# A decoder layer on one core: all heads' maxima in one transposition and one transfer, in a new order of steps

**Profile.** One profiled execution on the slowest core, in us unless ns is written; L12 is line 12 of the kernel. 1 busy time (PEld: TensorE's weight loads), 2 busy tenths in 40 slices (PEclk: granted clock), 3 DMA queues, 4 the chain that ended last, 5 costly groups with the idle time before them and its releaser, 6 DMA issues.

```text
span 321.1 us, 8430 instructions
## 1 busy us (share of the span) xinstructions
PE 284.7 (89%) x2991; PEld 204.0 (64%) x2991; DVE 218.1 (68%) x582; ACT 179.1 (56%) x388; POOL 118.0 (37%) x167
## 2 busy tenths in 40 slices
PE   8797789999999999989989998499999998988782
PEld 4454466657767767767767765256566766977671
DVE  5504942673795795795795798727888464599985
ACT  1532836567767767767767774645445865431330
POOL 7433242033253253253253685600010000288762
PEclk9999966999999999999999999959999999999998
DMA  7528600089396295198280323210232221123211
GB/s 246 203 66 305 215 13 1 3 240 242 74 306 140 54 311 140 53 303 230 70 231 19 91 79 90 76 51 24 77 100 83 84 68 50 35 59 89 59 44 45
DMA packets 27738, 37.47 MB, mean 117 GB/s; under 512 B 3441, under 2 KB 23345, under 8 KB 27697
## 3 DMA queue, kind: packets, MB, share of 16 engines
q1 hardware_dynamic: 26290, 33.95, 35.7%
q0 software_dynamic: 1152, 2.75, 2.9%
q10 hardware_dynamic: 256, 0.23, 0.3%
HBM read 20.54 MB, written 11.73 MB: 100 GB/s over the span
## 4 chain that ended last, share of the span: by engine, by line
PE 41%; DVE 22%; issue 21%; POOL 10%; ACT 2%; DMA 2%; SPq 1%; POOLq 0%; DVEq 0%; ACTq 0%
DVE mx L1073 7%; PE ppv L629 4%; PE ps L642 4%; PE pa L501 3%; PE pu L606 3%; PE pu L738 3%; DVE wex_l L1305 3%; PE pa L552 2%; PE pa L540 2%; POOL grouped L1406 2%; PE pa L578 2%; PE pu L785 2%; PE pu L615 2%; PE pd L805 2%; DMA values_in<-in_w_v 2%
## 5 line engine op out<-in xcount | busy, mean ns | idle before, releaser
L1073 DVE TENSOR_REDUCE mx<-pu 112x1 f32<-112x375 f32 x112 | 56.6, 540 | 6.9 <-PE pu L606 6.7
L901 ACT ACTIVATE pr<-ps 125x448 f32<-125x448 f32 x96 | 47.5, 543 | 10.0 <-PE ps L642 7.6
L606 PE MATMUL pu<-kp,qp 128*112 128x375 f16 x112 | 33.3, 344 | 7.4 <-DVE mx L1073 5.2
L642 PE MATMUL ps<-qp,kp 128*125 128x224 f16 x192 | 32.3, 279 | 2.3 <-ACT pr L901 1.9
L1346 POOL TENSOR_SCALAR kf<-kf 128x512 f32<-128x512 f32 x16 | 17.5, 1092 | 32.1 <-ACT kf L852 31.4
L642 PEld LDWEIGHTS ps<-qp,kp 128*125 128x125 f16 x192 | 20.9, 142 | 11.3 <-ACT pr L901 6.2
L606 PEld LDWEIGHTS pu<-kp,qp 128*112 128x112 f16 x112 | 13.6, 128 | 21.8 <-DVE mx L1073 15.8
L629 PE MATMUL ppv<-pr,vx 125*17 125x112 f32 x768 | 25.9, 264 | 0.0
L1394 POOL TENSOR_TENSOR hd_l<-hd,hd_h 128x224 f16<-128x224 f32 x16 | 10.3, 655 | 42.2 <-ACT hd_h L944 41.9
L1366 POOL TENSOR_TENSOR kc_l<-kc,kc_h 128x750 f16<-128x750 f32 x8 | 12.5, 1558 | 35.7 <-ACT kc_h L845 35.6
L629 PEld LDWEIGHTS ppv<-pr,vx 125*17 125x17 f32 x768 | 16.2, 97 | 6.7 <-issue 2.4
(11 more groups left out here) (220 smaller groups left out, 719.0 us busy)
## 6 DMA issues: line engine op xcount, KB each, us to landing
grouped<-zero SPq DMA_DIRECT2D x9, 768.0 KB, 9.8
wex<-in_w_experts SPq DMA_DIRECT2D x8, 768.0 KB, 6.7
vx<-in_ctx_rows SPq DMA_DIRECT2D x8, 408.0 KB, 3.3
kc<-in_ctx_cols SPq DMA_DIRECT2D x8, 375.0 KB, 8.6
kp<-kc_h SPq DMA_DIRECT2D x64, 46.9 KB, 3.7
xb<-grouped SPq DMA_DIRECT2D x18, 128.0 KB, 2.1
grouped<-ys SPq DMA_DIRECT2D x18, 128.0 KB, 1.7
x_both_in<-in_x_both SPq DMA_DIRECT2D x8, 240.0 KB, 8.5
```

Of the source, the lines that this page charges most:

```text
L606: nc.tensor.matmul(max_banks(b)[h % 2][0:T, 0:S2], qp[:, p, h // 2, h % 2], kp[:, p, h // 2], start=True, stop=True).then_inc(max_mm.sem, 1)
L642: mm = nc.tensor.matmul(psc[u % 2][0:CH, n * 2 * T:(n + 1) * 2 * T], kp[:, p, 2 * q + n, c * CH:(c + 1) * CH], qp[:, p, 2 * q + n].rearran ...
L901: nc.scalar.activation(pr[:, u % NP], psc[u % 2][0:CH, 0:4 * T], ACT.Exp, scale=1.0 / 16.0).then_inc(p_ready.sem, 1)
L1073: nc.vector.tensor_reduce(mx[:, h:h + 1], max_banks(b)[h % 2][0:T, 0:S2], AX_X, ALU.max).then_inc(max_ready.sem, 1)
```

**Old kernel.**

| what | value |
|---|---|
| median of three runs | 321.3 us |
| the profiled execution | 323.05 us, span 321.1 us |
| TensorE busy | 284.7 us (89%) |
| VectorE busy | 218.1 us (68%) |
| ScalarE busy | 179.1 us (56%) |
| GpSimd busy | 118.0 us (37%) |
| chain that ended last | PE 41%, DVE 22%, issue 21%, POOL 10%, ACT 2%, DMA 2% |
| largest group of VectorE: maxima, line 1073 | 112 times, 56.6 us |
| largest group of ScalarE: exponentials, line 901 | 96 times, 47.5 us |

**Computes.**

```python
def split(y):                                   # first attention
    return y.reshape(B, L, H, dh).transpose(0, 2, 1, 3).reshape(B * H, L, dh)
q = feature_map(split(x @ Wq.T + bq), orf)
k = feature_map(split(x @ Wk.T + bk), orf)
...
out = out[..., :-1] / out[..., -1:]
...
energy = jnp.einsum('nqhd,nkhd->nhqk', q, k)    # second attention, 16 heads
energy = jnp.where(mask == 0, -jnp.inf, energy)
attn = jax.nn.softmax(energy / jnp.sqrt(jnp.float32(D_MODEL)), axis=-1)
out = jnp.einsum('nhqk,nkhd->nqhd', attn, v).reshape(N, Lq, N_HEADS * D_V)
return out @ fc_w.T + fc_b
...
scores, expert_idx = jax.lax.top_k(probs, TOP_K)  # eight experts, two for each token
h = jnp.einsum('nh,ehd->end', xt, up_proj)
hidden = jax.nn.silu(h[..., :D]) * h[..., D:]
out_e = jnp.einsum('end,edh->enh', hidden, down_proj)
...
x = _layernorm(x + attention(x)); x = _layernorm(x + cross(x, ctx)); x = _layernorm(x + experts(x))
```

**Modification.** The 16 transpositions of the negated maxima become one, of the whole 112x16 tile. ScalarE copies the result (16 partitions of 112 tokens) to a new tile `nmt`, and then issues, from its own queue, a transfer of `nmt` into partition 96 of `qp`; unit0 and unit1 wait for that transfer. The next batch's first maxima, and the first two expert blocks, wait only for the copy to `nmt`. The three lists of steps are new. In MAIN, T.normalize, T.turn and T.output stand behind B.shift; A.high and A.low stand further ahead. HEAD has one W among its first maxima where it had two, and another among the units; TAIL has both of its W behind the maxima, and A.low behind B.shift.

```diff
--- before.py
+++ after.py
@@ -63,44 +63,44 @@
 LOOPS = 4
 
 HEAD = """
-    A.qk A.v A.high A.low A.k_features A.q_features A.kv A.read A.normalize A.turn A.output A.apply A.pack A.high
-    A.low B.max0 B.max1 A.qk B.max2 B.max3 B.max4 B.max5 A.v B.max6 B.max7 W W A.k_features B.max8 B.max9
-    A.q_features B.max10 B.max11 B.max12 B.max13 B.max14 B.max15 A.kv B.shift A.read A.normalize B.unit0 B.unit1
-    A.turn B.unit2 A.high A.low A.output B.unit3 B.unit4 A.apply B.values0 B.unit5 B.values1 B.unit6 B.unit7
-    B.values2 B.unit8 B.unit9 A.pack B.values3 B.values4 B.unit10 B.unit11 C.router B.gather B.max0 B.max1 A.qk
-    B.max2 B.max3 A.v B.max4 B.values5 B.max5 C.earlier B.max6 B.max7 B.max8 B.max9 T.normalize B.max10 B.max11
-    A.k_features B.max12 B.max13 A.q_features B.max14 B.max15 A.kv B.shift A.read T.turn B.unit0 B.unit1 A.normalize
-    T.output A.turn B.unit2 B.unit3 A.output B.unit4 B.unit5 B.values0 T.apply A.apply B.values1 T.turn_x B.unit6
-    B.unit7 B.values2 B.unit8 B.unit9 A.pack T.logits C.route1 B.unit10 B.unit11 C.route2 B.gather A.high
+    A.high A.qk A.v A.low A.k_features A.q_features A.kv A.read A.normalize A.turn A.output A.apply A.pack B.max0
+    B.max1 W A.qk B.max2 B.max3 B.max4 B.max5 B.max6 B.max7 A.high B.max8 B.max9 A.v B.max10 B.max11 C.router
+    A.k_features B.max12 B.max13 A.q_features B.max14 B.max15 A.kv B.shift A.read A.low A.normalize B.unit0 B.unit1
+    A.turn B.unit2 B.unit3 A.output B.unit4 B.unit5 B.values0 B.unit6 B.values1 B.unit7 B.values2 B.unit8 B.unit9
+    A.apply A.pack B.values3 B.values4 B.unit10 B.unit11 B.gather B.max0 B.max1 A.qk B.max2 B.values5 B.max3 B.max4
+    B.max5 T.normalize B.max6 B.max7 A.high A.v B.max8 A.low C.earlier B.max9 B.max10 A.k_features B.max11 B.max12
+    B.max13 A.q_features B.max14 B.max15 A.kv B.shift T.turn A.read T.output A.normalize B.unit0 B.unit1 B.unit2
+    A.turn B.unit3 T.apply T.turn_x A.output A.apply W B.unit4 B.unit5 B.values0 B.values1 B.unit6 B.values2 B.unit7
+    B.unit8 T.logits B.unit9 A.pack C.route1 B.unit10 B.unit11 B.values3 C.route2 B.gather B.max0 B.max1 C.route3
+    C.route4 C.route5 C.route6
 """
 MAIN = """
-    B.values3 B.max0 B.max1 B.values4 C.route3 C.route4 C.route5 C.route6 C.route7 B.values5 B.max2 B.max3 A.qk
-    B.max4 C.rank B.max5 B.max6 C.place A.v B.max7 B.max8 W A.low A.k_features B.max9 B.max10 A.q_features B.max11
-    B.max12 T.normalize B.max13 A.kv B.max14 T.turn B.max15 A.read B.shift A.normalize T.output A.turn B.unit0
-    B.unit1 A.output B.unit2 B.unit3 T.apply B.values0 B.unit4 B.unit5 B.values1 B.unit6 A.apply B.unit7 T.turn_x
-    B.values2 B.unit8 B.unit9 A.pack B.unit10 T.logits B.unit11 C.route1 C.route2 B.gather A.high
+    B.values4 B.values5 A.high B.max2 B.max3 A.qk A.low B.max4 C.route7 B.max5 B.max6 A.v B.max7 B.max8 W
+    A.k_features C.rank B.max9 B.max10 A.q_features C.place B.max11 B.max12 A.kv B.max13 B.max14 B.max15 A.read
+    B.shift T.normalize A.normalize T.turn A.turn T.output B.unit0 B.unit1 A.output B.unit2 B.unit3 B.values0
+    B.unit4 B.unit5 B.values1 T.apply A.apply B.unit6 B.unit7 T.turn_x B.values2 B.unit8 B.unit9 A.pack T.logits
+    B.unit10 B.values3 B.unit11 C.route1 C.route2 B.gather B.max0 B.max1 C.route3 C.route4 C.route5 C.route6
 """
 TAIL = """
-    B.values3 B.max0 B.max1 B.values4 B.values5 C.scatter C.route3 C.route4 C.scatter B.max2 C.scatter B.max3
-    C.route5 C.route6 C.route7 A.qk B.max4 C.rank C.place B.max5 A.v B.max6 T.normalize C.scatter W A.k_features
-    B.max7 B.max8 A.low T.turn T.output B.max9 A.q_features B.max10 B.max11 C.scatter A.kv T.apply B.max12 B.max13
-    T.turn_x A.read B.max14 B.max15 T.logits A.normalize C.route1 C.route2 A.turn C.scatter B.shift C.route3
-    C.route4 C.route5 C.route6 C.route7 C.rank C.place C.table A.output W B.unit0 B.unit1 B.unit2 B.unit3 B.values0
...
+    B.values4 C.scatter C.route7 B.values5 B.max2 B.max3 C.scatter A.qk B.max4 B.max5 C.scatter C.scatter C.scatter
+    C.rank C.place A.v B.max6 B.max7 A.high T.normalize A.k_features B.max8 B.max9 T.turn T.output B.max10 B.max11
+    T.apply A.q_features A.kv B.max12 T.turn_x B.max13 A.read B.max14 B.max15 A.normalize T.logits A.turn C.route1
+    C.route2 B.shift C.route3 A.low C.route4 C.route5 C.route6 C.route7 A.output C.scatter C.rank C.place C.table
+    A.apply W W B.unit0 B.unit1 B.unit2 B.unit3 B.values0 B.unit4 B.unit5 B.values1 B.unit6 B.unit7 B.values2
+    B.unit8 B.unit9 A.pack B.unit10 B.values3 B.unit11 S.turn_x B.values4 B.gather B.values5 B.max0 B.max1 S.turn_x
+    S.up S.turn_x S.up S.turn B.max2 S.turn_x S.up S.down B.max3 S.turn S.up S.turn S.turn_x S.down B.max4 B.max5
...
 """
 
 
@@ -223,6 +223,7 @@
         x1b = sb("x1b", [128, D])
         mx = sb("mx", [T, H])
         nm = sb("nm", [T, H], F16)
+        nmt = sb("nmt", [H, T], F16)
         NP = 4
         pr = sb("pr", [CH, NP, 4 * T])
         bo2 = sb("bo2", [128, QUADS, T])
@@ -311,6 +312,7 @@
 
         x_in, ctx_in = Landing(nc, ctx, "x_in"), Landing(nc, ctx, "ctx_in")
         spread_in = Landing(nc, ctx, "spread_in", 12)
+        nmrow_in = Landing(nc, ctx, "nmrow_in")
         v_in, mrow_in = Landing(nc, ctx, "v_in"), Landing(nc, ctx, "mrow_in")
         y_out = Landing(nc, ctx, "y_out")
         gathered, ys_out = Landing(nc, ctx, "gathered", 2), Landing(nc, ctx, "ys_out")
@@ -332,7 +334,7 @@
 
         kp_high, kp_low = count("kp_high"), count("kp_low")
         max_mm, max_ready = count("max_mm", H), count("max_ready", H)
-        nm_ready, nmt_mm, nmrow_ready = count("nm_ready"), count("nmt_mm", 2), count("nmrow_ready", 2)
+        nm_ready, nmt_mm, nmt_ready = count("nm_ready"), count("nmt_mm"), count("nmt_ready")
         s_mm, p_ready, pv_mm = count("s_mm", QUADS * NC), count("p_ready", QUADS * NC), count("pv_mm", QUADS * NC)
         bo2_ready, bot_mm = count("bo2_ready"), count("bot_mm")
         rdb_ready, bn_ready = count("rdb_ready"), count("bn_ready")
@@ -598,7 +600,7 @@
                         if b == 0:
                             pe.wait_ge(shift_row, 1)
                     if h < 2 and b < B - 1:
-                        pe.wait_ge(nmrow_ready.sem, nmrow_ready.back(b))
+                        pe.wait_ge(nmt_ready.sem, nmt_ready.back(b))
                     elif h < 2:
                         pe.wait_ge(p_ready.sem, p_ready.back(b))
                     else:
@@ -609,12 +611,8 @@
 
             def b_shift(b, p):
                 pe.wait_ge(nm_ready.sem, nm_ready.at(b))
-                for n in range(2):
-                    dst = max_banks(b)[n][:, 0:8 * T // 2].bitcast(F16)
-                    for h in range(8):
-                        mm = nc.tensor.transpose(dst[96:97, h * T:(h + 1) * T], nm[:, 8 * n + h:8 * n + h + 1],
-                                                 idh[0:T, 0:T], tile_position=(0, 96))
-                    mm.then_inc(nmt_mm.sem, 1)
+                dst = max_banks(b)[0][:, 0:T // 2].bitcast(F16)
+                nc.tensor.transpose(dst[0:H, 0:T], nm[:], idh[0:T, 0:T]).then_inc(nmt_mm.sem, 1)
 
             def values(b, p, u):
                 q, c = u // NC, u % NC
@@ -634,7 +632,7 @@
                 def step(b, p):
                     q, c = u // NC, u % NC
                     if u < 2:
-                        pe.wait_ge(nmrow_ready.sem, nmrow_ready.at(b))
+                        pe.wait_ge(nmrow_in.sem[p], nmrow_in.at(b, p))
                         pe.wait_ge(p_ready.sem, p_ready.back(b))
                     else:
                         pe.wait_ge(p_ready.sem, p_ready.at(b, u - 1))
@@ -729,7 +727,7 @@
                     pe.wait_ge(low_weights, E)
                 pe.wait_ge(xsl_ready.sem, xsl_ready.at(j))
                 if j < 2:
-                    pe.wait_ge(nmrow_ready.sem, nmrow_ready.at(B - 2, j + 1))
+                    pe.wait_ge(nmt_ready.sem, nmt_ready.at(B - 2))
                 else:
                     pe.wait_ge(hds_ready.sem, hds_ready.back(j, 2))
                 n = 0
@@ -885,11 +883,13 @@
                     nc.scalar.activation(qp[:, p, PAIRS // 2:PAIRS, h], src, ACT.Copy, scale=pick[:, h:h + 1]).then_inc(qp_ready.sem, 1)
 
             def b_shift(b, p):
-                for n in range(2):
-                    act.wait_ge(nmt_mm.sem, nmt_mm.at(b, n + 1))
-                    src = max_banks(b)[n][:, 0:8 * T // 2].bitcast(F16)
-                    nc.scalar.copy(qp[96:97, p, 4 * n:4 * n + 4].rearrange("p g h t -> p (g h t)"),
-                                   src[96:97, 0:8 * T]).then_inc(nmrow_ready.sem, 1)
+                act.wait_ge(nmt_mm.sem, nmt_mm.at(b))
+                if b:
+                    act.wait_ge(nmrow_in.sem[1 - p], nmrow_in.at(b - 1, 1 - p))
+                src = max_banks(b)[0][:, 0:T // 2].bitcast(F16)
+                nc.scalar.copy(nmt[:], src[0:H, 0:T]).then_inc(nmt_ready.sem, 1)
+                act.wait_ge(nmt_ready.sem, nmt_ready.at(b))
```

(18 more changed lines are left out.)

**Effect.** Run time went up by 4.4%.

The changed kernel is slower: 336.72 us in the median of four runs (333.6 to 341.8), against 322.35 us for the kernel before in the same comparison. The ratio is 1.044, with a 95% interval of 1.031 to 1.058. The profiled execution of the changed kernel has a span of 334.9 us against 321.1 us, 13.8 us more.

A forecast was written before the change was run, and what follows sets the result against it. The prediction took the steady loop as bound by a chain alternating between VectorE's maxima and TensorE, 24.1 us per batch. It summed 321.3 - 3.0 - 1.7 - 1.5 = 315.1 us and predicted 315.0 us, range 308.5 to 321.5 us.

The forecast's parts named there:

- The old path: Between negation and shifted scores: 16 transpositions at 0.90 us, two ScalarE copies at 1.70 us; shifted scores start after 2.58 us.
- the landing time of the transfer: Row's transfer into qp: lands after 1.9 us at best, 3.3 us in the middle; unit0 up to 1.4 us later.
- A smaller term: Before the row is sent: negation, transposition and copy together take an estimated 0.7 us.
- The way to a slower kernel: Row's transfer queues behind large loads and fills, landing after 6.4 us: 336 us; chance of slower 0.10.
- That sum: Slower case: unit0 about 4.5 us later in five loops, 0.9 us paid back each; 321.3 + 5 x 3.6 - 3.2 = 336 us.
- The net gain of 0.3 to 0.5 us per batch: Steady loop: transpositions and copies removed, second attention's steps filling most of the wait; 3 us over eight batches.
- filling TensorE's wait: Second attention's steps behind the maxima give TensorE work for most of the 2.6 to 4.0 us until the row lands.
- The gains of the new order at the ends: Head and tail: 1.7 us from a weight split leaving the maxima, 1.5 us from the keys' low half leaving the chain.
- One weight split fewer among the first maxima: Head: of two weight splits holding VectorE for 3.33 us, one leaves the maxima, worth 1.7 us.
- The keys' low half: Tail: GpSimd's low half of the keys, 1.51 us, leaves the chain.

**Why the prediction was wrong.**

**The main cause.** The kernel became slower because the row of negated maxima, now a transfer of 3.5 KB, has to pass through transfer engines at work on expert weights, fills and keys, and TensorE waits for it. It took 6.42, 4.68, 3.68 and 6.20 us from issue to landing in batches 1 to 4. With the expert weights and fills issued only behind the row, and the keys' copies thereby ahead of it, the same kernel took 322.36 us instead of 336.72 us, the row landed in 1.9 us in the median, and the same delay of loads left the old kernel at 322.57 us (321.33 us without it).

**The old path was read rightly.** The 16 transpositions of 0.95 us in all and the two copies of 1.70 us did lie between the maxima and the shifted scores, and they did shrink to 0.22 us and 0.24 us.

**The failed step was the landing time of the transfer.** The prediction took 1.9 us "at best and 3.3 us in the middle" from transfers into a neighbouring tile and let unit0 start "up to 1.4 us later than now". Measured, it started 4.9, 3.0, 2.0 and 4.5 us later in batches 1 to 4 (7.51 - 2.57, 5.77 - 2.81, 4.77 - 2.81 and 7.28 - 2.82). A smaller term was short too: negation, transposition and copy were estimated at 0.7 us, and the row was sent 1.04 us after the negation began. A median over a whole run mixes empty stretches and full ones. What counted was the traffic around the shift: 191 GB/s from the sending to the landing in batch 4, and 379 GB/s in the 6 us before the row was sent in batch 1. The trace of before showed the engines at work at its own shifts; these are the totals of 2.5 to 2.6 us behind the maxima of batches 1 to 4:

```profile
DMA packets 918, 1.02 MB, mean 393 GB/s; under 512 B 24, under 2 KB 900, under 8 KB 917
...
DMA packets 464, 0.30 MB, mean 121 GB/s; under 512 B 94, under 2 KB 454, under 8 KB 464
...
DMA packets 458, 0.36 MB, mean 143 GB/s; under 512 B 89, under 2 KB 426, under 8 KB 458
...
DMA packets 554, 0.73 MB, mean 293 GB/s; under 512 B 76, under 2 KB 443, under 8 KB 554
```

The two batches with the most traffic there are the two in which the row's transfer later took longest (6.42 and 6.20 us). GB/s alone do not rank the landings, though: beside 83 GB/s the row took 4.68 us, beside 114 GB/s 3.68 us.

**The way to a slower kernel was named, and held unlikely.** A landing of 6.4 us was put at 336 us, with a chance of 0.10 for the slower side; the measured time is 336.72 us. The mechanism is the one that was named, but that the two times agree so closely is luck. That sum took five batches with 4.5 us each. In truth four batches were late, by 14.3 us in all, and a second cost lay behind the wait, which the sum did not have: after the landings of 6.42, 4.68 and 6.20 us TensorE's granted clock (1.00 is 2.4 GHz) was 0.60 for 4.3 us, 0.51 for 2.9 us and 0.50 for 6.0 us, while it stayed at 1.00 behind the landing of 3.68 us and, in batches 2 to 4, in the run with the later loads. From batch 1 to batch 5 the changed kernel took 15.4 us more than that run (117.2 against 101.8 us). The later starts of the shifted scores account for 10.6 us of it (3.66 + 2.14 + 1.13 + 3.65); the other 4.8 us lie behind those starts, where the clock was low: 0.86, 1.35 and 2.50 us in the three batches with the lower clock and 0.06 us in the one without.

**The net gain of 0.3 to 0.5 us per batch does not exist even with a prompt row.** With the later loads a steady batch takes 24.3 us against 24.1 us before. The T steps of the second attention (output projection and layer norm) were counted as filling TensorE's wait. They are a chain of their own, in which TensorE waits for VectorE's reciprocals and products, and they put unit0 at 3.6 us after the negation instead of 2.8 us. From unit0 to the next negation the batch is only 0.6 us shorter (20.7 against 21.3 us). With the row copied as before, the kernel in the new order took 329.65 us, so the order costs about 8 us by itself. With the transfer in the old order the kernel took 339.4 us, so the transfer costs about 18 us by itself; both together cost 15.4 us (336.72 against 321.33 us). Whether the new order is worth having once the row comes promptly is not shown, as the transfer with the later loads was not tried in the old order.

**The gains of the new order at the ends.** One weight split fewer among the first maxima was put at 1.7 us. The first negation began at 45.4 us instead of 44.1 us, so nothing was gained there: the first split, now ahead of the third maximum, waited for weights that landed only at 29.8 us, and the granted clock was 0.69 from 37 to 44 us (0.92 before). At the negation of batch 1 the changed kernel was ahead, with 71.1 against 72.0 us, but the old kernel with the later loads, whose order of steps is that of before, was there at 69.3 us, so no gain is shown. The split that was moved among the units is not free either: in the run with the later loads, batch 1 to batch 2 took 28.8 us against 25.9 us, and there the split of 1.75 us on VectorE ran beside GpSimd's subtraction for `qs`, which lay on the chain and took 2.12 us where its median is 0.67 us. The keys' low half left the chain of the tail, put at 1.5 us; from batch 5 to the end the changed kernel is 4.3 us quicker. That this step is worth 1.5 us is not shown: with the row copied as before it is off the chain as well, yet that end is only 0.7 us shorter than before (150.2 against 150.9 us), with 1.96 us of weight splits on ScalarE on the chain.

**What stays open.** It was not tried how much of the row's delay is due to the large loads and how much to the keys' copies. The row was sent amid the keys' copies in all four batches, because these waited behind the large loads in SyncE's queue: in batch 3 they began 4.2 us before the negation, and 9.0 us before it with the later loads. Beside keys' copies alone (55 GB/s), in batch 1 with the later loads, the row took 2.8 us.

**What to carry to other kernels.**

A small transfer put on the path between two compute steps must be priced by the traffic at the moment it is sent, not by the median landing of similar transfers: here 1.7 to 2.5 us on engines almost idle and 3.7 to 6.4 us beside 80 to 190 GB/s. Look at the transfer engines' share in the windows around the step before replacing an on-chip copy, and issue the large loads behind the small transfer: that, with the keys' copies thereby ahead of it, was worth 14.4 us here. Steps moved into a wait fill it only as far as their own chain lets the waiting engine run.

**What the runs showed of the hardware.**

A queue of its own does not give a transfer free way. Of the row's 32 packets in batch 4 of the changed kernel, sent from ScalarE's queue at 158.81, 1 fell into the first 1.2 us, 11 and 18 into the next two stretches of 1.5 us, and 2 came later. With the large loads behind the row all 32 moved in three slices of 0.06 us, some 1.2 us after the sending. The Trainium skill, "DMA: Bandwidth & Descriptors", section "Queues, rings and completion order", states that each transfer engine goes round the queues that have work and switches only at packet boundaries; the trace agrees in kind, with the row's packets spread over more than 3 us and 1273 others moved between its sending and its landing. The same page of the Trainium skill, section "Anatomy of one DMA — SWDGE (gpsimd) path", puts the fixed cost of a transfer issued from GpSimd at about 2.0 us; the row, issued from ScalarE, took 1.7 us in batches 3 to 5 with the later loads, the engines 1% busy.

GpSimd's subtraction for `qs` took 2.12 us instead of 0.67 us beside a VectorE operation with two inputs. The timeline of the changed kernel with the large loads behind the row:

```profile
81.22 1.75 DVE L1312 SCALAR_TENSOR_TENSOR wex_l<-wex,wex_h 128x1536 f16<-128x1536 f32 x1
81.39 2.12 POOL L1382 TENSOR_TENSOR qs<-x,qs 112x256 f16<-112x256 f32 x1 [0.99 <-DVE qs L1063]
```

VectorE ended at 82.97 and GpSimd 0.54 us later. The Trainium skill, "SBUF — State Buffer", section "SBUF: two separate sides", states that VectorE with two inputs from that memory and a GpSimd operation that reads it share a pair of ports as an exclusive lock; the trace agrees, as GpSimd began beside VectorE but ended 0.54 us after VectorE, a little under its undisturbed 0.67 us.
